# A new order of work in the steps of an LSTM recurrence: turns, products and ScalarE's copies

### Which function is being tuned?

```python
def step(carry, x_t):
    h_prev, c_prev = carry
    combined = jnp.concatenate((x_t, h_prev), axis=1)      # 512 + 512
    f_t = sigmoid(combined @ W_f + b_f)
    i_t = sigmoid(combined @ W_i + b_i)
    c_tilde = tanh(combined @ W_c + b_c)
    c_t = f_t * c_prev + i_t * c_tilde
    o_t = sigmoid(combined @ W_o + b_o)
    h_t = o_t * tanh(c_t)
    return ((h_t, c_t), h_t)
_, hs = jax.lax.scan(step, (h0, c0), x)                     # 6250 steps, 512 hidden
```

### What does the change do?

ScalarE: in a kept step the copies to `kept` of banks 2 and 3 move from behind the gates of the first half to the step's begin; bank 1's copy to `state` moves behind the second cell gate; the copies of banks 0 and 1 to `kept` move behind the last tanh. In the rounds of changes the seed of acc0 follows directly behind its gate and the cell gate, then comes the second half's forget and input gate, then the first half's output gate; acc1's seed comes behind the second output gate. TensorE: banks 2 and 3 of h are turned earlier among the products, and the products with bank 0 and then 1 come ahead one by one; all of acc3's come last. VectorE: in a rough step bank 1's copy to `state` moves between the new cell values of banks 2 and 3.

```diff
--- before.py
+++ after.py
@@ -1412,8 +1412,13 @@
                         e.wait_ge(s_begin, r + 1)
                     elif kind not in ONE_PASS:
                         take_turned(SECOND, now - 1)
+                        if kind == "kept":
+                            keep(SECOND, s - 1)
                     forget_input(0)
                     cell_gate(0)
+                    if kind in ("change", "final"):
+                        seed(0)
+                        forget_input(1)
                     output_gate(0)
                     if kind == "rough":
                         forget_input(1)
@@ -1422,17 +1427,17 @@
                         output_gate(1)
                         new_cell(SECOND)
                     elif kind == "kept":
-                        if not first:
-                            keep(SECOND, s - 1)
                         new_cell(FIRST)
                         forget_input(1)
                         if not last:
-                            take_turned(FIRST, now)
+                            take_turned(FIRST[:1], now)
                         cell_gate(1)
+                        if not last:
+                            take_turned(FIRST[1:], now)
                         output_gate(1)
+                        new_cell(SECOND)
                         if not last:
                             keep(FIRST, s)
-                        new_cell(SECOND)
                     elif kind == "more":
                         new_cell(FIRST)
                         take_turned(FIRST, now)
@@ -1443,12 +1448,10 @@
                         if last:
                             take_turned(SECOND, now)
                     else:
-                        forget_input(1)
                         new_cell(FIRST)
                         cell_gate(1)
-                        seed(0)
+                        output_gate(1)
                         seed(1)
-                        output_gate(1)
                         new_cell(SECOND)
                         seed(2)
                 steps_of_round(e, kind, step)
@@ -1518,7 +1521,6 @@
                             e.wait_ge(s_state[k], now - 1)
 
                     def seeded(n):
-
                         if first:
                             return
                         if kind == "rough":
@@ -1535,57 +1537,85 @@
                             m.then_inc(s_acc[n], 1)
                         return m
 
+                    def turn_before(k):
+                        if not first:
+                            turn((k,), 1 - par, now - 1)
+
                     def one_pass():
                         if first:
                             e.wait_ge(s_begin, r + 1)
-                        if first or kind == "rough":
-                            for n in range(4 if first else 3):
+                            for n in range(4):
                                 m = add_rows(n)
-                            if first:
-                                m.then_inc(s_taken, 1)
-                        if not first:
-                            turn(FIRST, 1 - par, now - 1)
-                        if not first and kind != "rough":
+                            m.then_inc(s_taken, 1)
+                        if kind == "rough":
+                            if not first:
+                                add_rows(0)
+                                add_rows(1)
+                            turn_before(0)
+                            turn_before(1)
+                            if not first:
+                                add_rows(2)
+                            product(0, 0)
+                            product(1, 0)
+                            product(2, 0)
+                            turn_before(2)
+                            product(0, 1)
+                            turn_before(3)
+                            product(1, 1)
+                            for k in SECOND:
+                                product(0, k)
+                        else:
+                            turn_before(0)
+                            turn_before(1)
                             seeded(1)
-                        for n, k in ((0, 0), (1, 0), (0, 1), (1, 1)):
-                            product(n, k)
-                        if kind != "rough":
+                            product(0, 0)
+                            product(1, 0)
+                            product(0, 1)
+                            turn_before(2)
+                            turn_before(3)
+                            product(1, 1)
                             seeded(2)
-                        for k in FIRST:
+                            product(2, 0)
+                            for k in SECOND:
+                                product(0, k)
+                        for k in SECOND:
+                            product(1, k)
+                        for k in range(1, K):
                             product(2, k)
-                        if not first:
-                            turn(SECOND, 1 - par, now - 1)
-                        for n in range(2):
-                            for k in SECOND:
-                                product(n, k)
                         seeded(3)
-                        for k in FIRST:
-                            m = product(3, k)
+                        m = product(3, 0)
                         if not first:
                             m.then_inc(s_taken, 1)
-                        for n in range(2, 4):
-                            for k in SECOND:
-                                product(n, k)
+                        for k in range(1, K):
+                            product(3, k)
 
                     def two_passes():
+                        def added(n, k, begins=False):
+                            stated(k)
+                            if begins:
+                                e.wait_ge(s_sum[n], now - 1)
+                            m = products(n, (k,), OF_HIGH, begins)
+                            if k == K - 1:
+                                m.then_inc(s_acc[n], 1)
+
                         if first:
                             e.wait_ge(s_begin, r + 1)
                             e.wait_ge(s_clear, CLEARED + K)
-                        for k in FIRST:
-                            stated(k)
-                        for n in range(3):
-                            e.wait_ge(s_sum[n], now - 1)
-                            products(n, FIRST, OF_HIGH, True)
-                        if not first:
-                            turn(SECOND, 1 - par, now - 1)
+                        added(0, 0, begins=True)
+                        added(1, 0, begins=True)
+                        added(1, 1)
+                        added(2, 0, begins=True)
+                        turn_before(2)
+                        added(0, 1)
+                        turn_before(3)
                         for k in SECOND:
-                            stated(k)
-                        for n in range(2):
-                            products(n, SECOND, OF_HIGH, False).then_inc(s_acc[n], 1)
-                        e.wait_ge(s_sum[3], now - 1)
-                        products(3, FIRST, OF_HIGH, True)
-                        products(2, SECOND, OF_HIGH, False).then_inc(s_acc[2], 1)
-                        products(3, SECOND, OF_HIGH, False).then_inc(s_acc[3], 1)
+                            added(0, k)
+                            added(1, k)
+                        for k in range(1, K):
+                            added(2, k)
+                        added(3, 0, begins=True)
+                        for k in range(1, K):
+                            added(3, k)
                         turn(FIRST, par, now)
                         if last:
                             turn(SECOND, par, now)
@@ -1793,21 +1823,18 @@
                         forgotten(1)
                         new_h(FIRST)
                         taken_in(1)
+                        to_state = take_turned if kind == "rough" else moved
                         if not last:
-                            if kind == "rough":
-                                take_turned(FIRST)
-                            else:
-                                moved(FIRST[:1])
-                        for k in SECOND:
-                            new_cell(k)
+                            to_state(FIRST[:1])
+                        new_cell(SECOND[0])
+                        if not last and kind == "rough":
+                            to_state(FIRST[1:])
+                        new_cell(SECOND[1])
                         if not last and kind != "rough":
-                            moved(FIRST[1:])
+                            to_state(FIRST[1:])
                         new_h(SECOND)
                         if not last:
-                            if kind == "rough":
-                                take_turned(SECOND)
-                            else:
-                                moved(SECOND)
```

(1 more changed line is left out.)

### Where does the old version spend its time?

How to read it: one execution, slowest core, us unless ns; L and a number is a source line. 1 busy time by engine, 2 the same in 40 slices (tenths; PEclk the granted TensorE clock), 3 DMA queues, 4 the chain that set the end, 5 groups by cost and what they waited for, 6 DMA issues and landing times.

```text
span 2934.0 us, 53818 instructions
## 1 busy us (share of the span) xinstructions
PE 2525.1 (86%) x10566; PEld 1833.8 (63%) x10567; DVE 2159.8 (74%) x5752; ACT 1600.4 (55%) x4082; POOL 1006.6 (34%) x1011
## 2 busy tenths in 40 slices
PE   6978999999999999999699888888877777777775
PEld 5855777777777777777455566666654444444443
DVE  5747888888888888887566666766667666666665
ACT  4645555555555555555255445555546666566664
POOL 1216767677777677675300000000000000033332
PEclk9988999999999999999899999999989999999998
DMA  8548888888888788887655457667665554488884
GB/s 231 156 130 251 261 259 256 240 266 264 262 268 262 242 262 261 242 254 227 165 163 158 126 181 217 213 212 222 215 191 145 148 140 142 124 212 214 218 215 114
DMA packets 218674, 611.05 MB, mean 208 GB/s; under 512 B 63998, under 2 KB 73214, under 8 KB 188874
## 3 DMA queue, kind: packets, MB, share of 16 engines
q1 hardware_dynamic: 145808, 373.25, 43.5%
q0 software_dynamic: 72816, 237.24, 28.2%
HBM read 468.73 MB, written 141.62 MB: 208 GB/s over the span
## 4 chain that ended last, share of the span: by engine, by line
PE 30%; ACT 10%; DVE 9%; issue 2%; POOL 0%; DVEq 0%; ACTq 0%; POOLq 0%
PE acc L1478 28%; ACT acc L1408 3%; ACT gate L1374 3%; DVE total L1728 1%; ACT tc L1400 1%; DVE state L1749 1%; ACT state L1356 1%; ACT gate L1385 1%; DVE c L1766 1%; ACT total L1374 1%; DVE ic L1761 1%; DVE total L1730 1%; DVE state L1744 1%; DVE total L1732 1%; DVE h L1774 1%
## 5 line engine op out<-in xcount | busy, mean ns | idle before, releaser
L1478 PE MATMUL acc<-W_high,state 128*125 128x512 f32 x3008 | 954.5, 416 | 155.1 <-ACT state L1356 48.0
L790 POOL DMA_INDIRECT kept<-ln_table,slab x800 | 825.1, 1031 | 389.1 <-issue 238.5
L1478 PEld LDWEIGHTS acc<-W_high,state 128*125 128x125 f32 x3008 | 536.6, 188 | 377.4 <-ACT acc L1408 107.1
L824 ACT ACTIVATE high<-kept 128x512 fp32r<-128x512 f32 x800 | 471.9, 628 | 346.6 <-DMA kept<-ln_table,slab 260.1
L981 DVE TENSOR_TENSOR low_part<-kept,high 128x512 fp32r<-128x512 f32 x800 | 522.4, 691 | 32.3 <-ACT high L824 26.2
L1314 POOL TENSOR_TENSOR out<-h,lx 125x512 f32<-125x512 f32 x50 | 63.7, 1274 | 1303.7 <-DVE h L1774 1303.7
L872 PE MATMUL agg<-high,onehot 128*125 128x512 f32 x800 | 332.3, 415 | 21.0 <-DVE low_part L981 20.7
L872 PE MATMUL agg<-low_part,onehot 128*125 128x512 f32 x800 | 320.4, 401 | 0.0
L1478 PE MATMUL acc<-W_low,state 128*125 128x512 f32 x800 | 316.0, 395 | 0.0
L1374 ACT ACTIVATE gate<-acc 125x512 f32<-125x512 f32 x200 | 119.6, 598 | 263.7 <-PE acc L1478 263.7
L892 PE MATMUL gps<-Wx_high,zT_high 128*125 128x512 f32 x800 | 217.5, 393 | 0.8 <-ACT zT_high L859 0.8
(11 more groups left out here) (231 smaller groups left out, 3941.0 us busy)
## 6 DMA issues: line engine op xcount, KB each, us to landing
xg<-total_rows SPq DMA_DIRECT2D x100, 896.0 KB
xg<-gate_rows SPq DMA_DIRECT2D x88, 896.0 KB
gate_rows<-gout SPq DMA_DIRECT2D x200, 224.0 KB
total_rows<-total SPq DMA_DIRECT2D x50, 896.0 KB
kept<-ln_table,slab POOLq DMA_INDIRECT x800
lx<-x_rows POOLq DMA_DIRECT2D x50, 250.0 KB, 6.5
out_dram<-out POOLq DMA_DIRECT2D x50, 250.0 KB, 2.9
held<-in_x_dram SPq DMA_DIRECT2D x25, 448.0 KB
```

The costliest lines, as they stand in the source:

```text
L790: e.indirect_dma_start(out=rows[j % RING][:, :], out_offset=None, in_=table[:, :], in_offset=bass.IndirectOffsetOnAxis(ap=slabs[j // SLAB] ...
L824: e.activation(high[j % PARTS][:, :], rows[j % RING][:, :], ACT.Copy).then_inc(s_high, 1)
L1478: m = e.matmul(acc[n][0:L, :], stationary[:, k, :], weights[:, k, n // 2, n % 2].rearrange("p s c -> p (s c)"), start=begins, stop=(k == K ...
```

### What were the times without the change?

| | |
|---|---|
| time, median of 3 runs | 2939.04 us (2936.15 to 2944.34) |
| profiled execution | 2935.55 us, span 2934.0 us, mean granted clock 0.969 |
| PE busy | 2525.1 us (86%) |
| DVE busy | 2159.8 us (74%) |
| ACT busy | 1600.4 us (55%) |
| products with W_high in the recurrence (L1478) | 3008, 416 ns each |
| products with W_low (L1478) | 800, 395 ns each |
| idle before products, for ScalarE's `state` (L1356) | 48.0 us |
| chain that ended last: PE acc L1478 | 28% of the span |
| rough round, PE between two first products | 1500.98 to 1507.30 us |
| rough round, waits of PE for `state` (L1744) | 0.24 and 0.33 us a step |

### What happened to the run time?

Faster: a run takes 5.8% less time than it did.

The changed kernel takes 2769.35 us (median of 8 runs, 2761.76 to 2773.18), the kernel before 2937.28 us beside it (median of 8). The ratio is 0.9423, with a 95% interval of 0.941 to 0.9436. The prediction was 2850 us with a range of 2820 to 2890 us: the direction was right, the gain of 168 us is nearly twice the 89 us that were forecast, and the time lies outside the range.

The account below looks back on a forecast made before the run. It took the recurrence's step-after-step chain as the bound, with in-order TensorE neither free nor full. Gains of 69, 17 and 13 us make 99, less some ten for new waits: 2850 us, between 2820 and 2890 us.

Parts of the forecast that it names:

- the early turns: TensorE turns banks 2 and 3 after three products; a final step's second-bank products come about 2.0 us behind the first, not 2.6.
- the filled waits: TensorE products fill waits: 0.57 us before a kept step's second half, 0.24 and 0.33 us in a rough step.
- the delay of 0.2 us from ScalarE's order: Final step: input gate and a seed now stand before the output gate, pushing h back by about 0.2 us.
- the completion of the third accumulator: Final step: the shorter road from the third accumulator to the forget gate gives a little back; no figure given.
- The feared stall at the early turns: Slower case: TensorE stalls because h of banks 2 and 3 isn't there yet; 98 steps make 2959 us; slower, chance 0.03.
- The kept round: 17 us predicted: First products wait for one ScalarE copy, not two, and two products fill 0.57 us: about 0.35 us a step, 17 us.
- The rough round: 13 us predicted: Third seeding product and a product fill waits of 0.24 and 0.33 us: 0.35 us a step, 13 us.
- The rounds of changes: 69 us predicted: Change and final rounds: earlier second-bank products, less small losses, net about 0.7 us a step over 98 steps, 69 us.
- The discount: Some ten us taken off the 99 us for new waits, above all in the final round, DMA engines 0.82 busy.

### Why was the prediction wrong in size?

**The main cause.** TensorE runs its turns and products in the order written, and the change turns the second half of h as soon as it exists. In a final step the second half's h starts as long behind the first gate as before (4.29 and 4.26 us), and its turn 0.83 us sooner (4.64 against 5.47 us). The second pair of turns started 1.76 us behind the first product before, with h ready 0.72 us earlier (done at 2608.59 us, turned at 2609.31 us); after the change it starts 0.85 us behind it. Products with the banks that are already there fill the time in which the turned values are copied. TensorE's new order alone took 2764.64 us, 0.9405 of the kernel before (0.9382 to 0.9427), as much as the whole change (0.9423); ScalarE's and VectorE's new order alone took 2980.4 us, 1.0135. The changed kernel with only the turns put back behind the products of banks 0 and 1 took 2916.72 us, 0.9923: 147 of the 168 us are lost.

**The second cause, which doesn't add to the first.** The change also completes the third accumulator (acc2, the second half's forget and input gate) ahead of the fourth (acc3). With only acc3's products moved ahead of acc2's remaining ones the kernel took 2861.42 us, 0.9729: 92 us are lost, about 28 of them in steps at a lower granted clock. 147 and 92 us are together more than the gain, so the two can't be given shares of it. Turned early, the second half's h is no longer ready and waiting, and what delays it delays the step; before, it lay ready for 0.72 us in a final step, and a delay up to that could pass unseen (this is argued from the timelines, no run tried it). In the kept round this order hardly matters: the step took 8.64 us, against 8.56.

The Trainium skill, page "TensorE: Matmul & The Clock Gate", section "Step-by-step: what each phase is for", says that matmuls stay in program order and that only weight loads are pulled ahead. The trace agrees: the turn of an h that had been ready for 0.72 us started only behind the products written ahead of it.

**The direction and the mechanism: right in the main.** The prediction named the early turns, the filled waits and the delay of 0.2 us from ScalarE's order. That delay is there: from the first half's gate to h it was 2.37 us (2603.84 to 2606.21 us) and is 2.54 us. It named the completion of the third accumulator too, as "a little". The feared stall at the early turns is small: in a final step the turns start 0.35 us behind the start of h, and the load for them waits 0.15 us.

**The kept round: 17 us predicted, 45.2 us measured.** This is the largest error. The prediction named two waits, the first product's for two copies and the 0.57 us ahead of the second half, and counted 0.35 us a step for both, with no reason for so little. Measured is 0.92 us (9.48 to 8.56), and the two waits alone make up 0.78 us of idle time that went (0.41 and 0.57 us before, 0.20 us left). That is the step that failed here. The parts: the first sum comes 0.51 us earlier behind the first product (4.91 to 4.40 us); and the road from there to the next first product is 0.41 us shorter (4.57 to 4.16 us), about 0.3 of it because acc1 is complete two products behind acc0 instead of four, so that the cell gate's sum comes 0.61 instead of 0.92 us behind the other. The prediction left that second part out, and no run put it back alone. With only the turns put back late this step took 9.34 us, so here too the early turns are most of it, 0.78 us: the shorter road of 4.16 us stayed in that kernel, but the first sum came 5.18 us behind the first product.

**The rough round: 13 us predicted, 36.8 us measured.** The prediction filled waits of 0.24 and 0.33 us, 0.57 us together, and counted 0.35 us; measured is 0.97 us a step (6.33 to 5.36). (Its rough step of 6.5 us came from a window that runs past the round's end at 1690.6 us.) The step that failed: besides the waits, the gates themselves come sooner. In the kernel before, timeline of a rough step:

```profile
1503.94 0.60 ACT L1374 ACTIVATE total<-acc 125x512 f16<-125x512 f32 x1 [2.14 <-PE acc L1478]
...
1505.46 0.60 ACT L1374 ACTIVATE total<-acc 125x512 f16<-125x512 f32 x1 [0.37 <-PE acc L1478]
...
1505.95 0.50 ACT L1400 ACTIVATE total<-total 125x128 f16<-125x128 f16 x2
...
1506.36 0.42 DVE L1774 TENSOR_TENSOR h<-total 125x128 f16<-125x128 f16 x2
```

and in the changed kernel:

```profile
1500.96 0.60 ACT L1374 ACTIVATE total<-acc 125x512 f16<-125x512 f32 x1 [1.54 <-PE acc L1481]
...
1502.12 0.60 ACT L1374 ACTIVATE total<-acc 125x512 f16<-125x512 f32 x1
...
1503.01 0.42 DVE L1804 TENSOR_TENSOR h<-total 125x128 f16<-125x128 f16 x2
```

ScalarE ran the second half's gate ahead of the first half's tanh, and waited 0.37 us there for acc2, which TensorE finished only after two products for acc3. Now acc2 is finished first, that wait is gone, and h of the first half comes 2.05 instead of 2.42 us behind the first gate. The prediction mentioned this road and called it "a little"; it is 0.37 us in every rough step. With acc3's products ahead of acc2's again, the changed kernel took 2861.42 us, 0.9729, and a rough step 6.04 us; part of that is a new wait of 0.41 us for the seed of acc3. With only the turns put back late a rough step took 5.80 us, so that the early turns are worth 0.44 of the 0.97 us there. From the first product to the first gate it was 2.96 us (1500.98 to 1503.94 us) and is 2.31 us (1504.00 to 1506.31 us): these 0.65 us are the early turns and the filled waits together. Some 0.05 us go back from h to the next product.

**The rounds of changes: 69 us predicted, 89.9 us measured.** A step of the change round fell by 0.85 us (7.00 to 6.15), one of the final round by 0.78 us (7.04 to 6.26), where 0.7 was forecast; over 49 steps each that is 80 of the 89.9 us. The mis-sized term: the second half's first products were put 2.0 us behind the first product, and the load for them starts 1.66 us behind it. The term that was left out: the kernel before has seven longer steps at a lower granted clock in these rounds, 1.27 us each, and the changed one has none; these 9 us are nearly all of the remaining 10.

**The discount: ten us taken off for new waits, none measured.** The final round, with the DMA engines 0.92 busy, gained 43.4 us, nearly as much as the change round with 0.56 (46.5 us).

**ScalarE's new order is not the gain.** In the rounds of changes it costs a little: with TensorE's order alone these two rounds took 12 us less (316.6 and 314.7 us against 321.0 and 322.4). In the kept round it changes nothing (447.2 against 447.1 us). The gain beside TensorE's is VectorE's in the rough step, 5.54 to 5.36 us, where the copy of bank 1 no longer stands ahead of bank 2's new cell value; that kernel's rough order differs from the changed one only there.

### What carries over to other kernels?

In a recurrence, look where TensorE's turns stand among its products: if the timeline shows that the turned value had been ready for a while, move the turn up and let products with older operands fill the copy's time. Then ask which accumulator the next engine's queue reads first, since a gate that waits in an in-order queue holds back all behind it, and complete the accumulators in that order. Here undoing either alone lost more than its part of the gain (147 and 92 of 168 us), so each has to be tried with the other in place. When one step of a loop is re-ordered, draw the new step whole, from gate to gate, for each kind of step. Here single waits were added up, and these at about half their length (0.35 of 0.78 us in a kept step, 0.35 of 0.57 us in a rough one); the forecast had little more than half of the gain.

### What did the runs show of the hardware?

Before the change the rounds of changes had a longer step every 72 to 85 us, and the changed kernel has none. The kernel before around one, the window with it and the next:

```profile
2270.00:2280.00 10.00, 8.33 (x29) 5.50 (x29) 6.13 (x20) 5.88 (x16) 0.00 (x0) 0.83 0.37 102
2280.00:2290.00 10.00, 6.87 (x27) 4.14 (x26) 7.46 (x29) 7.50 (x23) 0.00 (x0) 1.00 0.58 169
```

The granted clock is 1.00 in the neighbour (2.4 GHz) and 0.83 in this window, so that TensorE ran part of it at 1.2 GHz. The step there took 8.27 us against 7.00, from turn to turn (2273.17 to 2281.44 us). The change round has three such steps and the final one four. In the steps ahead of this one TensorE was idle three times, for 0.38, 0.90 and 0.49 us. With acc3 ahead of acc2 it was idle once for 0.40 and once for 1.09 us in a step, and the longer step came every 20 to 34 us in the change round:

```profile
2340.00:2380.00 40.00, 31.98 (x118) 21.53 (x118) 28.66 (x99) 26.72 (x74) 0.00 (x0) 0.91 0.52 143
```

The changed kernel, with 0.40 and 0.76 us in a step of the change round and 0.38 and 0.85 us in a final one, and TensorE's order alone, with 0.56 and 0.47 us, show 1.00 through these two rounds, but for the first microseconds of each. What in these patterns makes the clock fall was not tried, and stays open.

In a kept step, at a granted clock of 1.00, products of 512 columns start 0.23 us apart (2070.58, 2070.81 and 2071.04 us in the changed kernel), while each is shown with about 0.40 us. The Trainium skill, page "TensorE: Matmul & The Clock Gate", section "Wait — 56ns, not 53.3ns?", gives 215.7 ns from start to start for 512 columns at full clock. This trace differs a little: from 2073.27 to 2075.13 us there are eight spacings of about 232 ns. It is the measured spacing that a step of 32 products has to be summed with, not the shown duration.
